# A five-layer leaky tanh recurrence: loops over chunks and waves written out

**Trace summary.** The page is one execution under the profiler, slowest core; times in us unless marked ns, Lnnn a source line. Parts: engine busy times, 40 slices in busy tenths (PEclk is TensorE's granted clock), DMA queues, the critical chain, the costliest instruction groups (busy, mean ns, idle before and its releaser), DMA issues.

```text
span 917.1 us, 12967 instructions
## 1 busy us (share of the span) xinstructions
PE 903.3 (98%) x4055; PEld 750.2 (82%) x4055; DVE 694.4 (76%) x720; ACT 691.1 (75%) x960; POOL 3.3 (0%) x84
## 2 busy tenths in 40 slices
PE   6999999999999999999999999999999999999997
PEld 5888888888888888888888888888888888888886
DVE  3688777787786877778687787777778678777785
ACT  5378888877677888877776888887767688888873
POOL 1000000000000000000000000000000000000000
PEclk9899999999999999999999999999999999999998
DMA  3000000000000000000000000000000000000000
GB/s 124 1 1 1 0 0 0 0 24 1 0 1 13 0 0 0 0 0 23 0 0 0 11 0 0 0 0 0 0 0 0 11 0 0 0 0 0 0 0 12
DMA packets 6327, 5.11 MB, mean 6 GB/s; under 512 B 412, under 2 KB 6312, under 8 KB 6312
## 3 DMA queue, kind: packets, MB, share of 16 engines
q1 hardware_dynamic: 6144, 4.92, 1.7%
q10 hardware_dynamic: 168, 0.01, 0.0%
HBM read 3.88 MB, written 1.05 MB: 5 GB/s over the span
## 4 chain that ended last, share of the span: by engine, by line
PE 98%; DVE 1%; DMA 1%; ACT 0%; issue 0%; SPq 0%
PE ps L169 95%; PE ps L346 1%; PE ps L252 1%; DMA x_rows<-in_r_x_dram 1%; PE ps L264 1%; ACT tgt L479 0%; PE ps L297 0%; DVE g L650 0%; DVE t_lo L619 0%; PE ps L237 0%; ACT u_sb L417 0%; DVE h_hi L654 0%; PE ps L303 0%; DVE h_lo L656 0%; DVE t_hi L617 0%
## 5 line engine op out<-in xcount | busy, mean ns | idle before, releaser
L169 PE MATMUL ps<-t_lo,w_hi 128*128 128x512 f32 x1264 | 493.6, 391 | 0.2 <-DVE t_lo L554 0.2
L169 PE MATMUL ps<-t_hi,w_hi 128*128 128x512 f32 x1264 | 492.4, 390 | 0.0
L169 PE MATMUL ps<-t_hi,w_lo 128*128 128x512 f32 x1264 | 492.3, 389 | 0.0
L479 ACT ACTIVATE tgt<-ps,bias,down_tab 128x512 f32<-128x512 f32 x372 | 282.4, 776 | 84.8 <-PE ps L169 84.7
L619 DVE SCALAR_TENSOR_TENSOR t_lo<-tgt,up_tab,t_hi 128x1024 fp32r<-128x1024 f32 x186 | 238.9, 1284 | 112.0 <-ACT t_hi L489 107.7
L169 PEld LDWEIGHTS ps<-t_hi,w_lo 128*128 128x128 f32 x1264 | 237.6, 188 | 50.0
L169 PEld LDWEIGHTS ps<-t_hi,w_hi 128*128 128x128 f32 x1264 | 237.7, 188 | 49.4
L169 PEld LDWEIGHTS ps<-t_lo,w_hi 128*128 128x128 f32 x1264 | 237.7, 188 | 49.4 <-DVE t_lo L554 0.6
L479 ACT ACTIVATE tgt<-ps,bias 128x512 f32<-128x512 f32 x254 | 173.1, 687 | 99.5 <-PE ps L169 99.3
L619 DVE SCALAR_TENSOR_TENSOR t_lo<-tgt,t_hi 128x1024 fp32r<-128x1024 f32 x126 | 154.4, 1225 | 66.7 <-ACT t_hi L489 63.3
L479 ACT ACTIVATE tgt<-u_sb,bias,ramp_tab 128x512 f32<-128x512 f32 x124 | 93.7, 805 | 0.1
(11 more groups left out here) (58 smaller groups left out, 158.3 us busy)
## 6 DMA issues: line engine op xcount, KB each, us to landing
x_rows<-in_r_x_dram SPq DMA_DIRECT2D x4, 512.0 KB, 3.5
w_rows<-in_L_rec_Ws_dram SPq DMA_DIRECT2D x5, 256.0 KB, 6.3
out_dram<-y_sb SPq DMA_DIRECT2D x4, 256.0 KB, 2.2
w_in_rows<-in_L_rec_W_in_dram SPq DMA_DIRECT2D x1, 256.0 KB, 4.5
head_rows<-in_L_rec_W_head_dram SPq DMA_DIRECT2D x1, 128.0 KB, 5.9
b_head_all<-in_L_rec_b_head_dram SPq DMA_DIRECT2D x1, 64.0 KB, 5.1
w_scale<-in_L_rec_scales_dram ACTq DMA_DIRECT2D x1, 2.5 KB, 4.2
bias_rows<-in_L_rec_b_in_dram ACTq DMA_DIRECT2D x1, 1.0 KB
```

Of the source, the lines that this page charges most:

```text
L169: last = nc.tensor.matmul(out, w[:, k, cols], v[:, k, :], start=(start and k == 0 and i == 0), stop=(k == HB - 1 and i == len(ops) - 1), s ...
L479: nc.scalar.activation(tgt[l][:, parity, o, :], source, ACT.Tanh, bias=bias[:, 1 + l, o:o + 1], scale=scale).then_inc(tanh_done[l], 1)
```

**Old kernel.**

| | before |
|---|---|
| median of 3 runs | 918.45 us (918.38 to 918.62) |
| span of the profiled execution | 917.1 us |
| mean granted TensorE clock | 0.993 |
| TensorE busy | 903.3 us, 98% of the span |
| VectorE busy | 694.4 us, 76% |
| ScalarE busy | 691.1 us, 75% |
| GpSimd busy | 3.3 us |
| share of the final chain of waits | PE 98%, DVE 1%, DMA 1% |
| TensorE's longest waits | 6.0 us for the biases' DMA at the start, 2.4 us for ScalarE's `u_sb` |
| instructions | 12,967 |

**Task.**

```python
x_emb = x @ W_in.T + b_in
Wsc = Ws * scales[:, None, None]          # Ws is (5, 256, 256)
h0 = jnp.zeros((L, x.shape[0], H), x.dtype)

def step(h, _):
    pre = jnp.concatenate([x_emb[None], h[:-1]], axis=0)
    tgt = jnp.tanh(jnp.einsum('lbi,loi->lbo', pre, Wsc) + bs[:, None, :])
    h_new = (1.0 - ALPHA) * h + ALPHA * tgt     # ALPHA is 0.5
    return (h_new, None)
h_final, _ = jax.lax.scan(step, h0, None, length=30)
return h_final[-1] @ W_head.T + b_head
```

**Change tried.** The tables and their semaphore go, and every hardware loop becomes a Python loop, so that wave numbers, buffers, counts of waits and scales are constants in the program.

```diff
-        up_tab = sb("up_tab", [P, WAVES])
-        down_tab = sb("down_tab", [P, WAVES])
-        ramp_tab = sb("ramp_tab", [P, WAVES])
...
             def steady(c, end):
-                with pe.Fori(SEAM, end - 1, 2) as m:
+                for m in range(SEAM, end - 1, 2):
                     for i in range(2):
...
             seam(None, 0)
-            with pe.Fori(0, NCH - 1) as c:
+            for c in range(0, NCH - 1):
                 steady(c, WAVES - AHEAD)
...
             act.wait_ge(u_mm, 1)
-            address = act.alloc_register("address")
-
-            def taken_after_wait(value, least, most):
-
-
-                act.reg_mov(address, value)
-                return act.snap(address, min_val=least, max_val=most)
-
...
                         source = ps[:, Z_BANK[l] + o, :]
-                    if isinstance(w, int):
-                        scale = RAMP[w] if l == 1 else DOWN[w]
-                    else:
-                        at = taken_after_wait(w, 1, WAVES - 1)
-                        scale = (ramp_tab if l == 1 else down_tab)[:, bass.ds(at, 1)]
+                    scale = RAMP[w] if l == 1 else DOWN[w]
                     nc.scalar.activation(tgt[l][:, parity, o, :], source, ACT.Tanh, bias=bias[:, 1 + l, o:o + 1],
...
                     act.wait_ge(mm_done[2], 2 * n - 2)
-                up = UP[w] if isinstance(w, int) else up_tab[:, bass.ds(taken_after_wait(w, 1, WAVES - 1), 1)]
+                up = UP[w]
                 nc.scalar.mul(t_hi[1][:, parity].rearrange("p b n -> p (b n)"),
...
             def steady(c, end):
-                with act.Fori(SEAM, end - 1, 2) as m:
+                for m in range(SEAM, end - 1, 2):
                     for i in range(2):
...
             seam(None, 0)
-            act.wait_ge(tab_ready, 1)
-            with act.Fori(0, NCH - 1) as c:
+            for c in range(0, NCH - 1):
                 steady(c, WAVES - AHEAD)
...
                 dve.wait_ge(y_mm, c + 1)
-                nc.vector.tensor_tensor(y_sb[:, bass.ds(c, 1)].rearrange("p a n o -> p (a n) o"),
+                nc.vector.tensor_tensor(y_sb[:, c],
                                         ps[:, HEAD_BANK, :].rearrange("p (n o) -> p n o", o=OUT),
...
             def steady(c, end):
-                with dve.Fori(SEAM, end - 1, 2) as m:
+                for m in range(SEAM, end - 1, 2):
                     for i in range(2):
                         for l in range(1, L):
                             w = m + (i - (l - 1))
-                            wave(l, c, w, up_tab[:, bass.ds(w, 1)], False, (i - (l - 1)) % 2)
+                            wave(l, c, w, UP[w], False, (i - (l - 1)) % 2)
...
             dve.wait_ge(b_head_in, 16)
-            dve.wait_ge(tab_ready, 1)
-            with dve.Fori(0, NCH - 1) as c:
+            for c in range(0, NCH - 1):
                 steady(c, WAVES - AHEAD)
```

More of the change, by code:

```diff
@@ L126, in leaky_tanh_stack @@
         ident_ready = sem("ident_ready")
-        tab_ready = sem("tab_ready")
         bias_T = sem("bias_T")
@@ L221, in _ @@
                                     pattern=[[-1, P]], channel_multiplier=1).then_inc(ident_ready, 1)
[L223 to L227, removed]
         @block.tensor
```

**Estimate beforehand.** The prediction took TensorE to bound the kernel where the change acts. Removed loop ends gave 0 us and ScalarE's savings were off the path, so 918.4 + 0 = 918.4 us, range 917.0 to 920.6 us.

**Outcome.** The edit cost 2.3% of the run time.

The written-out kernel took 940.01 us (median of 4 runs, 939.21 to 941.39) beside 918.54 us for the kernel before on the same chip. The ratio is 1.0234, 95% interval 1.0220 to 1.0249: slower by 21.5 us.

The account below looks back on a forecast made before the run.

Parts of the forecast that it names:

- TensorE sets the end and no wait of it changes: In the loops TensorE is busy 40.00 of 40.00 us at full clock; the chain that ends last is 98% TensorE.
- A loop end costs TensorE nothing, so removing 31 gives 0 us: Inner loop on TensorE: 80 matmuls across a loop end keep 0.2268 us each, so removing 31 ends gives 0 us.
- More instructions to fetch, at some 60 packets, probably without effect: TensorE's instruction fetch: written-out waves raise 15 packets to some 60; little weight given to these showing.
- ScalarE gets about 33 us less work, which turns into waiting: ScalarE's tanh: 776 to 687 ns with constant scales, about 33 us less work, off the path, becoming longer waits.
- Sum: 918.4 + 0 = 918.4 us: Whole kernel: 918.4 us before plus 0 us from the change; within 0.2% given chance 0.81.
- The strongest way to a slower time: Some 45 more instruction fetches at 2.2 us; one in ten showing adds 10 us, 928 us; little weight, no own chance.

**Why the prediction was wrong.**

The prediction was 918.4 us, within 917.0 to 920.6; the kernel took 940.01 us, 2.34% more than the 918.54 us beside it.

The main cause is the place of the moving operands in SBUF. Taking out the three scale tables moved `t_hi` and `t_lo`, which 3,744 of TensorE's products read, from multiples of 256 bytes to 128 bytes past one, and the distance between two products grew from 0.2268 to 0.2325 us: 0.0057 x 3,744 = 21.3 us of the 21.5 us measured. With 128 unused bytes put in where the tables were, and nothing else changed, the written-out kernel took 918.63 us (ratio 0.9998, 0.9989 to 1.0008). With the same 128 bytes added to the kernel before, all loops and tables kept, it took 940.21 us (1.0228, 1.0210 to 1.0245).

- **TensorE sets the end and no wait of it changes: right.** Its waits are 5.7, 2.4, 1.5 and 0.2 us after the change, and its chain is 98% of the span in both. That is why a pace 2.5% lower came through whole.
- **A loop end costs TensorE nothing, so removing 31 gives 0 us: right.** It was read from 80 matmuls across a loop end at an even 0.2268 us. With 128 unused bytes that restore the addresses, the written-out kernel takes what the loops take, 918.63 beside 918.76 us.
- **More instructions to fetch, at some 60 packets, probably without effect: right.** There were 53 packets, and the kernel with restored addresses fetched the same 53. The Trainium skill, Runtime: NRT & Kernel Launch, section "Instruction fetch mechanics", says that the cost of passing from one 16 KiB block of instructions to the next is mostly hidden. The runs agree: 38 packets more, and a ratio of 0.9998. The same section says that a taken branch to a far target stalls the fetch, and that kernels prefer to be unrolled for that. At this kernel's loop ends TensorE shows no such stall (918.76 us with loops, 918.63 us without); no run here shows whether a target lay far enough for one.
- **ScalarE gets about 33 us less work, which turns into waiting: right in kind, too small.** Its busy time fell by 691.1 - 646.1 = 45.0 us. The 33 us counted only the tanh on PSUM (776 ns against 687 ns for 372 instructions), and a little too high, as that group's busy time, part of which overlaps, fell by 27.7 us. The tanh on `u_sb` also fell (805 to 713 ns), by 11.5 us, and the high part of layer 1 by 5.9 us. Its waits for TensorE's products ahead of the tanh rose from 84.7 + 99.3 = 184.0 to 251.8 us. None of it moved the end.
- **"Sum: 918.4 + 0 = 918.4 us": the step that failed.** It holds TensorE's pace of 0.2268 us a product constant through the change. The tables were costed as the work that fills them (3.3 us on GpSimd) and reads them; that they are also 384 bytes of SBUF, allocated ahead of every operand of the wave products, was not looked at. The strongest way to a slower time was named as instruction fetches that show, 928 us; the cause was another, and at 940 us it lay outside the range.

The rival that ScalarE and VectorE get in TensorE's way fell with two runs and a trace. Both work on `tgt`, which was shifted too. With `tgt` left shifted and only the tensors behind it restored the kernel took 918.62 us; with `tgt` restored and those behind it shifted, 941.31 us. Both engines also write `t_hi` and `t_lo`, but in the written-out kernel a product took 0.2324 us on average whether one of them was writing these (1,755 steps) or neither was (590 steps).

**What to carry to other kernels.**

A tensor that is added, removed or resized moves every tensor allocated behind it: before costing such a diff, compute the start addresses of TensorE's operands in both versions. Where TensorE is busy all the time, a pace measured in one layout holds only for that layout, and a difference in busy time with equal clock and equal waits, as here, is a reason to look there. To compare two codes, keep the addresses: one pad of 128 bytes separated "the code changed" from "the layout changed" here.

**What the runs showed of the hardware.**

- For products of 128x512 in fp32r at full granted clock the start of the moving operand in SBUF matters. At multiples of 256 bytes they follow each other every 0.2267 us, at 128 past one every 0.2324 us, at 192 past one every 0.2334 us. A remainder of 256 mod 512 (before) and 0 mod 512 (padded) made no difference, 918.5 and 918.6 us. The Trainium skill, SBUF — State Buffer, section "Operand start alignment", lets a 4-byte operand start at any multiple of 4 and says that this is about legality, not speed. All layouts here are legal by it, and they differ by up to 2.8% in time.
- The cost is not one per product. With only every third product shifted the kernel took 938.49 us, nine tenths of the full loss, and went at 0.2333 us in one stretch and 0.2285 us in another with the same operands. The pace changed after breaks in the row of these products: to the faster one after the transposes of `x`, back to the slower one after the head, at each of the three chunk changes. Which of the two a stretch takes may hang on how it was entered; no run was made on that.
- Left open: why the start matters. The weights lay at multiples of 256 in every kernel, so whether it is the moving operand's own address or its place relative to the weights was not tried, nor were other widths or types.
